# Reordering the preparation of the first turn in a fused linear-attention and mixture kernel

**Profile.** One profiled execution on the slowest core, in us unless ns is written; L12 is line 12 of the kernel. 1 busy time (PEld: TensorE's weight loads), 2 busy tenths in 40 slices (PEclk: granted clock), 3 DMA queues, 4 the chain that ended last, 5 costly groups with the idle time before them and its releaser, 6 DMA issues.

```text
span 387.5 us, 6525 instructions; the slowest of 8 cores (382.0 to 387.5 us)
## 1 busy us (share of the span) xinstructions
PE 352.3 (91%) x2205; PEld 310.5 (80%) x2205; DVE 253.7 (65%) x698; ACT 185.3 (48%) x389; POOL 153.7 (40%) x286
## 2 busy tenths in 40 slices
PE   6979999998988878899999999899988999979996
PEld 5767888887976767778888789796877977879995
DVE  4465454435788797966999687996766653463653
ACT  2241221112596557675678666695644845232110
POOL 8501121000031965628757359583297660002200
PEclk9889999999999998989999999999999999998999
DMA  6999985000050100403003130000300695000000
GB/s 152 235 327 318 333 293 159 31 0 0 3 188 2 29 0 2 163 3 81 2 1 104 62 109 1 2 3 0 98 13 0 189 326 146 3 0 2 2 0 14
DMA packets 13679, 32.87 MB, mean 85 GB/s; under 512 B 3408, under 2 KB 7248, under 8 KB 12112
## 3 DMA queue, kind: packets, MB, share of 16 engines
q1 hardware_dynamic: 13648, 32.47, 27.6%
HBM read 32.34 MB, written 0.13 MB: 84 GB/s over the span
## 4 chain that ended last, share of the span: by engine, by line
PE 61%; ACT 13%; DVE 11%; DMA 5%; issue 4%; SPq 3%; POOL 2%; ACTq 0%; POOLq 0%; DVEq 0%
PE pb L1719 8%; PE pb L1518 8%; PE pb L1608 7%; PE pb L1636 5%; DMA arena<-expert_w 5%; PE pb L1520 4%; PE pb L1623 3%; PE pb L1544 2%; PE pb L1543 2%; ACT arena L713 2%; PE pb L1505 2%; DVE arena L1261 2%; PE pb L1700 2%; PE pb L1530 2%; PE pb L1745 2%
## 5 line engine op out<-in xcount | busy, mean ns | idle before, releaser
L589 POOL TENSOR_TENSOR arena<-arena 128x256 f32<-128x256 f32 x56 | 40.1, 738 | 60.3 <-PE pb L1751 31.5
L1311 DVE SCALAR_TENSOR_TENSOR arena<-pb,arena 128x255 f32<-128x255 f32 (+2 forms) x144 | 50.9, 424 | 9.2 <-ACT arena L761 9.2
L1608 PE MATMUL pb<-arena 128*128 128x192 f32 x224 | 47.9, 340 | 2.9 <-POOL arena L568 2.9
L565 POOL TENSOR_TENSOR arena<-arena 128x256 f32<-128x256 f32 x56 | 39.2, 700 | 21.5 <-PE pb L1608 21.5
L1636 PE MATMUL pb<-arena 128*128 128x128 f32 x192 | 33.3, 290 | 9.6 <-ACT arena L713 9.2
L1608 PEld LDWEIGHTS pb<-arena 128*128 128x128 f32 x224 | 36.5, 193 | 4.7 <-POOL arena L568 4.1
L1719 PE MATMUL pb<-xnT,arena 128*128 128x256 f32 (+1 forms) x192 | 39.6, 353 | 0.5 <-ACT xnT L643 0.5
L1636 PEld LDWEIGHTS pb<-arena 128*128 128x128 f32 x192 | 27.2, 190 | 15.9 <-ACT arena L713 13.4
L1518 PE MATMUL pb<-arena 128*128 128x256 f32 (+1 forms) x192 | 39.4, 327 | 0.0
L1719 PEld LDWEIGHTS pb<-xnT,arena 128*128 128x128 f32 x192 | 32.7, 195 | 3.7 <-ACT xnT L643 0.7
L1518 PEld LDWEIGHTS pb<-arena 128*128 128x128 f32 x192 | 31.0, 191 | 3.0 <-DVE arena L1100 0.3
(11 more groups left out here) (215 smaller groups left out, 742.4 us busy)
## 6 DMA issues: line engine op xcount, KB each, us to landing
arena<-expert_w SPq DMA_DIRECT2D x12, 1088.0 KB, 18.8
arena<-head_w SPq DMA_DIRECT2D x4, 1536.0 KB, 7.3
arena<-expert_scale SPq DMA_DIRECT2D x12, 320.0 KB, 14.9
arena<-gate_w SPq DMA_DIRECT2D x4, 514.0 KB, 3.7
arena<-out_w SPq DMA_DIRECT2D x4, 512.5 KB, 5.8
arena<-route_w SPq DMA_DIRECT2D x12, 144.0 KB, 13.3
arena<-head_w SPq DMA_DIRECT2D x4, 256.0 KB, 3.2
shw<-shared_gu SPq DMA_DIRECT2D x1, 704.0 KB, 7.6
```

The lines of the kernel that those rows point to most:

```text
L565: nc.gpsimd.tensor_tensor(k2[:, :, 0:2 * nb], k2[:, :, 0:2 * nb], first.unsqueeze(3).broadcast_to([P, 2, 2 * nb, m]), ALU.mult).then_inc(S ...
L589: nc.gpsimd.tensor_tensor(r2, r2, by.unsqueeze(3).broadcast_to([P, QH, nb, m]), ALU.mult).then_inc(S["kr_scaled"], 1)
L1311: V.scalar_tensor_tensor(out=whole, in0=shifted_in, scalar=small[:, hp, h, 4 * z + i:4 * z + i + 1], in1=whole, op0=ALU.mult, op1=ALU.add) ...
L1608: last = MM(bank[:, hh].rearrange("p z (n m) -> p z n m", m=m), krp[l % 2][:, h, :], later, start=True, stop=True)
```

**Starting point.**

| what | value |
|---|---|
| time, median of 3 runs | 386.36 us (385.94 to 389.23) |
| profiled execution, its own time | 389.24 us |
| its span, slowest core (8 cores) | 387.5 us (382.0 to 387.5) |
| TensorE busy | 352.3 us (91%) |
| VectorE busy | 253.7 us (65%) |
| ScalarE busy | 185.3 us (48%) |
| GpSimd busy | 153.7 us (40%) |
| chain that ended last | TensorE 61%, ScalarE 13%, VectorE 11%, DMA 5% |
| granted TensorE clock, mean by core | 0.978 to 0.991 |

**Computes.**

```python
q = _short_conv(x @ Wq, conv_q)      # 4 taps along the tokens, then silu
k = _short_conv(x @ Wk, conv_k)
v = _short_conv(x @ Wv, conv_v)
q = _l2norm(q.reshape(B, T, H, Dk))
k = _l2norm(k.reshape(B, T, H, Dk))
beta = jax.nn.sigmoid(x @ Wb)
g = (x @ Wf1 @ Wf2).reshape(B, T, H, Dk)
g = -jnp.exp(A_log)[:, None] * jax.nn.softplus(g + dt_bias.reshape(H, Dk))
gexp = jnp.exp(g)
# per token: S = S * gexp; upd = (v - k S) * beta; S = S + k upd; o = q S
```

**Modification.** In the preparation alone (turn -1), ScalarE runs silu and squares (now on ScalarE, before on VectorE) ahead of the softplus. VectorE, not ScalarE, adds the bias to the decay logits out of PSUM and computes min(x, -x), which ScalarE exponentiates with scale 1 instead of taking the absolute value and using scale -1. The projection of the second values (`v1`) stays in the preparation, in another PSUM bank, and its convolution on VectorE moves into turn 0, level 0. TensorE takes q0, q1 and v0 ahead of the token weights; the filler is one block of 18 behind the norm sums' products in place of blocks of 20 and 12.

```diff
@@ -43,7 +43,7 @@
-WARM_START, WARM_TURNS, WARM_TAIL, WARM_ROUTER, WARM_SHORT, WARM_SUMS, WARM_KEYS = 10, 18, 5, 9, 4, 20, 12
+WARM_START, WARM_TURNS, WARM_TAIL, WARM_ROUTER, WARM_SHORT, WARM_KEYS = 10, 18, 5, 9, 4, 18
 PASS_CHUNKS = (tuple(range(CHUNKS)), (OUT,))
@@ -61,7 +61,7 @@
 LAST = [(["kt0"], [], []), (["gt0"], [], []), (["gt1"], [], []), ([], [], ["vt0"]), (["vt1"], [], []),
         ([], [], []), ([], [], [])]
-PREPARE = ["k0", "k1", "q0", "q1", "g0", "g1", "v0", "v1", "sk0", "sk1", "sq0", "dg0"]
+PREPARE = ["k0", "k1", "q0", "q1", "v0", "g0", "g1", "v1", "sk0", "sk1", "sq0", "dg0"]
 def schedule(turn):
@@ -83,12 +83,13 @@
 ITEM_FREED = {}
 for _item in ITEMS:
-    ITEM_FREED[_item] = sum(n != "dg0" and n not in CONV_ITEMS for _, n in ITEMS[:ITEM_AT[_item] + 1])
-PREPARE_BANK = {"k0": 5, "k1": 6, "q0": 3, "q1": 7, "g0": 0, "g1": 1, "v0": 5, "v1": 6, "sk0": 0, "sk1": 1, "sq0": 3,
+    ITEM_FREED[_item] = sum(n != "dg0" and n not in CONV_ITEMS and not (turn < 0 and n in ("g0", "g1"))
+                            for turn, n in ITEMS[:ITEM_AT[_item] + 1])
+PREPARE_BANK = {"k0": 5, "k1": 6, "q0": 3, "q1": 7, "g0": 0, "g1": 1, "v0": 5, "v1": 4, "sk0": 0, "sk1": 1, "sq0": 3,
                 "dg0": 7}
@@ -355,7 +356,7 @@
             "gu_full", "silu_done", "h_made", "rows_cleared", "da_full", "daw_made", "out_full", "out_acc",
             "ffn_over", "attn_over", "stored",
             "beta_full", "beta_exp", "beta_made", "xf_full", "xf_ev",
-            "head_in", "head_g_in", "gate_w_in", "gate_made", "out_w_in0", "out_w_in1", "pj_full", "pj_free", "conv_lead", "conv_tap", "silu_head", "silu_v", "sq_head", "g_step",
+            "head_in", "head_g_in", "zg_set", "gate_w_in", "gate_made", "out_w_in0", "out_w_in1", "pj_full", "pj_free", "conv_lead", "conv_tap", "silu_head", "silu_v", "sq_head", "g_step",
             "ea_made", "na_made", "sp_made", "ge_made", "rn_made", "qk_made",
             "kr_set", "kr_made", "kr_scaled", "packed", "kq_back", "vw_set", "near_set", "aq_set", "beta_next", "beta2_made", "paired", "lvl_upd", "tot_made",
             "al_full", "bt_made", "masked", "p_full", "p_ev", "d_full", "vw_upd0", "vw_upd1",
@@ -399,6 +400,8 @@
         def item_bank(turn, name):
             return pb[BANK_OF[turn, name]]
+        beta_bank = pb[PR][:, W:2 * W]
         def bank_free(eng, turn, name):
             before = BANK_BEFORE[turn, name]
@@ -406,6 +409,8 @@
                 return
             if before[1] == "dg0":
                 eng.wait_ge(S["aq_set"], before[0] + 2)
+            elif before[0] < 0 and before[1] in ("g0", "g1"):
+                eng.wait_ge(S["zg_set"], int(before[1][1]) + 1)
             elif before[1] in CONV_ITEMS:
                 eng.wait_ge(S["conv_tap"], CONV_TAPS * (convolved(*before) + 1))
             else:
@@ -700,10 +705,12 @@
             layernorm(1)
             def token_weights():
                 act.wait_ge(S["beta_full"], 1)
-                nc.scalar.activation(ebeta, pb[4][:, 0:CHUNKS * H].rearrange("p (n h) -> p n h", n=CHUNKS),
+                nc.scalar.activation(ebeta, beta_bank[:, 0:CHUNKS * H].rearrange("p (n h) -> p n h", n=CHUNKS),
                                      ACT.Exp, scale=-1.0).then_inc(S["beta_exp"], 1)
+            def low_rank_decays():
                 act.wait_ge(S["xf_full"], 1)
-                nc.scalar.copy(xfT, pb[2][:, 0:T]).then_inc(S["xf_ev"], 1)
+                nc.scalar.copy(xfT, pb[PR][:, 0:T]).then_inc(S["xf_ev"], 1)
             def pcopy(q, l):
@@ -847,11 +854,13 @@
                 hp = turn + 1
                 if step == 0:
                     nc.scalar.activation(nega[:, 0, :], small[:, hp, :, C_AL - C_CONV], ACT.Exp).then_inc(S["ea_made"], 1)
+                    if turn < 0:
+                        return
                     act.wait_ge(S["pj_free"], ITEM_FREED[turn, "g1"])
                     nc.scalar.activation(eg, zg, ACT.Abs).then_inc(S["g_step"], 1)
                 elif step == 1:
                     act.wait_ge(S["g_step"], 3 * hp + 1)
-                    nc.scalar.activation(eg, eg, ACT.Exp, scale=-1.0).then_inc(S["g_step"], 1)
+                    nc.scalar.activation(eg, eg, ACT.Exp, scale=1.0 if turn < 0 else -1.0).then_inc(S["g_step"], 1)
                 else:
                     act.wait_ge(S["g_step"], 3 * hp + 2)
                     nc.scalar.activation(eg, eg, ACT.Ln, bias=1.0).then_inc(S["g_step"], 1)
@@ -869,23 +878,25 @@
                                          scale=nega[:, 1, h:h + 1]).then_inc(S["ge_made"], 1)
             def prepare():
-                for name in ("k0", "k1"):
+                for name in ("k0", "k1", "q0", "q1"):
                     evacuate(-1, name)
+                act.preload_act_table_set("silu_and_others")
+                evacuate(-1, "v0")
+                silu(0, 0, kqs[0])
+                low_rank_decays()
+                square(0, 0)
+                silu(0, 1, kqs[1])
+                square(0, 1)
+                act.preload_act_table_set("natural_log_exp_and_others")
                 token_weights()
-                for name in ("q0", "q1", "g0", "g1"):
+                for name in ("sk0", "sk1"):
                     evacuate(-1, name)
                 for step in range(3):
                     softplus(-1, step)
-                for name in ("v0", "v1"):
-                    evacuate(-1, name)
-                act.preload_act_table_set("silu_and_others")
-                for z in range(2):
-                    silu(0, z, kqs[z])
-                act.preload_act_table_set("natural_log_exp_and_others")
+                evacuate(-1, "sq0")
                 decays(-1)
-                for name in ("sk0", "sk1", "sq0"):
-                    evacuate(-1, name)
                 keys(0)
+                evacuate(-1, "v1")
             def turn(q):
                 prep = q + 1 < NQ
@@ -1168,8 +1179,8 @@
                 dve.wait_ge(S["beta_next"], 1)
                 dve.wait_ge(S["consts"], N_CONSTS)
-                link(V.tensor_copy(by_chunk(beta)[:, OUT], pb[4][:, 2 * H:3 * H].rearrange("p (g e) -> p g e", e=2)))
-                V.tensor_tensor(by_chunk(beta2), by_chunk(beta), pb[4][:, 0:2 * H].rearrange("p (c g e) -> p c g e", c=CHUNKS, e=2),
+                link(V.tensor_copy(by_chunk(beta)[:, OUT], beta_bank[:, 2 * H:3 * H].rearrange("p (g e) -> p g e", e=2)))
+                V.tensor_tensor(by_chunk(beta2), by_chunk(beta), beta_bank[:, 0:2 * H].rearrange("p (c g e) -> p c g e", c=CHUNKS, e=2),
                                 ALU.mult).then_inc(S["beta2_made"], 1)
             def set_up(q, g):
@@ -1313,9 +1324,17 @@
             CONVS = {0: ["k0"], 1: ["k1"], 2: ["q0", "q1"], 3: ["v0"], 4: ["v1"]}
-            def square(hp, z):
-                dve.wait_ge(S["silu_head"], 2 * hp + z + 1)
-                V.tensor_tensor(flat2(acc[z]), kqs[z], kqs[z], ALU.mult).then_inc(S["sq_head"], 1)
+            def logits():
+                dve.wait_ge(S["small_in"], SMALL_IN)
+                for hh in range(2):
+                    dve.wait_ge(S["pj_full"], ITEM_AT[-1, f"g{hh}"] + 1)
+                    for h in range(2 * hh, 2 * hh + 2):
+                        last = V.tensor_scalar(zg[:, h * T:(h + 1) * T], item_bank(-1, f"g{hh}")[:, (h - 2 * hh) * T:(h - 2 * hh + 1) * T],
+                                               small[:, 0, h, C_DT - C_CONV:C_DT - C_CONV + 1], None, ALU.add)
+                    last.then_inc(S["zg_set"], 1)
+                dve.wait_ge(S["zg_set"], 2)
+                V.scalar_tensor_tensor(out=eg, in0=zg, scalar=-1.0, in1=zg, op0=ALU.mult, op1=ALU.min).then_inc(S["g_step"], 1)
             def softplus(hp):
@@ -1341,19 +1360,15 @@
                     turn_inverses(q, 0, g)
             def prepare():
-                for name in ("k0", "k1"):
+                for name in ("k0", "k1", "q0", "q1"):
                     conv(-1, name)
+                logits()
                 token_weights()
-                for name in ("q0", "q1"):
-                    conv(-1, name)
+                conv(-1, "v0")
                 next_beta()
+                norm(0, 0)
                 softplus(0)
-                conv(-1, "v0")
-                for z in range(2):
-                    square(0, z)
-                conv(-1, "v1")
-                for z in range(2):
-                    norm(0, z)
+                norm(0, 1)
                 for g in range(2):
                     set_up(0, g)
                 first_level(0)
@@ -1376,6 +1391,8 @@
                             turn_inverses(q, l, g)
                         if prep and l == 5:
                             norm(q + 1, g)
+                    if q == 0 and l == 0:
+                        conv(-1, "v1")
                     if prep:
                         for name in CONVS.get(l, []):
                             conv(q, name)
@@ -1757,11 +1774,11 @@
                 pe.wait_ge(S["small_in"], SMALL_IN)
                 for n in range(CHUNKS):
```

(19 more changed lines are left out.)

**Forecast.** The prediction took ScalarE to bound the preparation before turn 0. It summed 386.4 - 1.5 (shorter preparation) + 0.5 (convolution in turn 0) = 385.4 us and predicted 385.3 us, range 383.6 to 387.1.

**Outcome.** Run time went down by 0.55%.

The changed kernel takes 385.47 us (median of 20 runs, 383.99 to 413.67); the kernel before, run beside it, takes 388.04 us (median of 20, 385.48 to 414.72). The ratio is 0.9945, 95% interval 0.9924 to 0.9965: 2.1 us faster (388.04 x 0.0055), 1.4 to 2.9 us. Disturbed runs, over 1.5% above the fastest of their kernel, are left out of the ratio.

A forecast was written before the change was run, and what follows sets the result against it.

The forecast's parts named there:

- ScalarE does 1.9 us less ahead of the key copies: Preparation: logits' evacuation, absolute value and half the value leads leave ScalarE, two squares come; net 1.9 us less work.
- ScalarE bounds it: Preparation, second layer norm to turn 0's first level: ScalarE sets the length, busy 17.3 of 18 us.
- Some 0.4 us of it is lost: Preparation: ScalarE's wait for norm sums and VectorE's softplus maximum beside GpSimd take back 0.4 us, leaving about 1.5 us.
- The softplus maximum runs under GpSimd's set-up: Preparation: VectorE, taking about 2.5 us of logits work, runs this maximum during GpSimd's set-up; part of the 0.4 us loss.
- The second values' convolution costs turn 0 0.5 us: Turn 0, level 0, VectorE: 2.4 us fills 1.76 us of idle time and pushes the rest about 0.5 us, once.
- The strongest way to the slower side: Turn 0's first level exposes the whole 2.4 us convolution and TensorE's clock returns lower: about 388 us.
- its clock half: Key product: TensorE's filler ends 3 us before it, so TensorE returns at a granted clock below 1.00; not priced separately.

**Why the prediction was right, and which of its terms were off.**

The prediction was 385.3 us (383.6 to 387.1), with 1.5 us gained in the preparation and 0.5 us lost in turn 0. The median came out at 385.47 us. Against the kernel before, run on the same chip, the change brings 2.1 us (ratio 0.9945, 0.9924 to 0.9965), twice the 1.0 us of the sum. The sign was right, the mechanism in part, the size was not. That the absolute number fits to 0.2 us is luck: the kernel before had moved from 386.36 to 388.04 us with more runs, and the measured ratio on the 386.36 us that the sum started from gives 384.2 us.

**The main cause.** VectorE took the bias and the absolute value of the decay logits from ScalarE, in an order in which the softplus ends the preparation. With these two back on ScalarE alone, the distance from the first projection to the key product that opens turn 0 went from 23.16 to 26.26 us (25.73 in the kernel before). The whole kernel was then 0.6% slower than before (0.2 to 1.0%), more than the distance says, in part by the lower clock behind TensorE's longer idle time. The other parts make this possible and bring little by themselves: with only the order changed the distance was 25.57 us, with only the second values' convolution moved in the kernel before it was 25.73. Nor was it the softplus maximum getting rid of its collision with GpSimd (2.59 to 1.23 us): in the kernel before ScalarE's own queue was only 0.17 us behind VectorE's chain there, so that alone could bring no more. Put back into the changed kernel, that convolution costs 1.65 us and the squares on VectorE 0.88 us. The three costs add up to 5.6 us where the whole change brings 2.56: each loads an engine that had become tight. Whether the logits would help on VectorE in the old order was not tried.

**ScalarE does 1.9 us less ahead of the key copies: right.** Its busy time in the preparation fell from 20.58 to 18.60 us, 1.98 us. The squares cost 1.06 and 0.63 us, forecast 1.06 and 0.55. What VectorE took for it, the logits with their bias and the minimum, cost 1.67 and 1.23 us, 2.90 in place of the forecast 2.5.

**"ScalarE bounds it": only half right.** This was read from busy shares, 17.3 of 18 us. The chain of the kernel before ran over VectorE from 109.90 to 115.97 us: softplus maximum 2.59, convolution 2.34, squares 1.14 us. ScalarE was right behind, by 0.17 us at the keys' norm sums. Moving the second values' convolution alone took 0.77 us from ScalarE and changed nothing, as it then waited 0.74 us for the first norm sum; taking 1.69 us from it in the changed kernel, with the squares put back on VectorE, made the stretch 0.88 us longer. Two engines were level, and the gain needed both.

**"Some 0.4 us of it is lost", in waits for the norm sums and beside GpSimd: the mis-sized term.** ScalarE's idle time in the preparation fell from 5.14 to 4.56 us instead of growing. It does wait for the norm sums, 0.61 and 0.17 us (0 and 0.17 before), but its waits up to the softplus shrank more: between the first evacuations and up to the logits they were 0.89, 0.76, 0.52, 0.27 and 0.24 us, and up to the squares they now are 0.89, 0.27 and 0.30 us. The preparation thus gained 2.56 us, not 1.5.

**"The softplus maximum runs under GpSimd's set-up": the wrong instruction.** It did so in the kernel before (2.59 us) and no longer does (1.23 us). GpSimd's set-up starts later, too, and hits the queries' norm: 2.29 us for 512 columns, 0.68 us where nothing ran beside it (with the logits put back on ScalarE). That norm ended at 121.49 us, 0.5 us before the key copies were done, so it cost nothing.

**The second values' convolution costs turn 0 0.5 us: too much.** It cost 0.14 us, moved alone in the kernel before and in the full change alike (2.56 us gained at the key product, 2.42 at the second turn's). With the convolution moved alone, VectorE reaches the first level's update 0.34 us later (38.59 us after the first projection in place of 38.25), and a part of that was slack. The forecast's own rows, 2.4 us into 1.76 us of idle time, leave 0.6 us rather than 0.5; both are above what was measured.

**The strongest way to the slower side, the convolution exposed whole and a lower clock at the key product (388 us): its clock half came true.** TensorE stood idle for 2.57 us before the key product, and on six of eight cores its granted clock then fell to the lower level (1.2 of 2.4 GHz); the product took up to 2.05 us in place of 1.13. With the filler before it lengthened from 18 to 28 products the idle time was 0.34 us and no core fell. But the price was 0 to 0.6 us by core, since in the first level TensorE waits for GpSimd anyway: 1.72 us on a core at the full clock, 0.33 us on the profiled core at the lower one. The convolution was not exposed whole: 0.14 us of its 2.4 came through.

**What to carry to other kernels.**

Where two engines are nearly fully busy in a stretch, follow the chain of waits before saying which one bounds it, and price a transfer on both sides: the engine that takes the work has to be relieved too, or the gain turns over to its chain. Pieces that bring nothing when moved alone can be the condition for another piece's gain, so a part should be tested both alone and by leaving it out. When a set-up on GpSimd is released by a result that moves, look at which VectorE instruction it will then stand beside.

**What the runs showed of the hardware.**

A VectorE instruction with two SBUF inputs beside a GpSimd one is not merely slowed, it waits for it. GpSimd's instruction ran from 118.06 to 120.94 us, the queries' norm was issued at 119.20 and ended at 121.49, 0.55 us after GpSimd's, and takes 0.68 us alone. Who waits depends on who comes first: with only the order changed, the softplus maximum on VectorE kept its 1.21 us and GpSimd's set-up took 5.34 us in place of the 3.05 us of the kernel before. By the Trainium skill, page "SBUF — State Buffer", section "Who interferes with whom", a VectorE instruction with two SBUF inputs contends with a GpSimd one that reads SBUF, the port pair they share is an exclusive lock, and issue order decides which of them blocks. Both cases agree.

Idle time of 2.57 us was enough for the lower granted clock on six of eight cores of the changed kernel, in the same place of the same program, and 0.85 us of idle before that product on none of eight before. Idle time of 4.22 to 4.43 us there, in the three kernels with the logits, the convolution or all the work moved back, brought it on all eight cores (1.20 to 2.05 us for the product). Low stretches later in turn 0 came in seven of eight cores of the profiled execution before and in two of eight after, each worth about 1.7 to 2.1 us, as much as the whole change; the distance from the first projection to the key product, equal to 0.03 us on all cores of a run, settled what the times alone could not.
